# AdaLN block with gated attention and a table-coded FFN: row load, statistics and bias add in another order

**Trace summary.** How to read it: one execution, slowest core, us unless ns; L and a number is a source line. 1 busy time by engine, 2 the same in 40 slices (tenths; PEclk the granted TensorE clock), 3 DMA queues, 4 the chain that set the end, 5 groups by cost and what they waited for, 6 DMA issues and landing times.

```text
span 1008.2 us, 12879 instructions
## 1 busy us (share of the span) xinstructions
PE 924.3 (92%) x4364; PEld 431.8 (43%) x4364; DVE 597.6 (59%) x1379; ACT 432.1 (43%) x652; POOL 137.1 (14%) x127
## 2 busy tenths in 40 slices
PE   4948668868999999999999999999999999999998
PEld 1324334333444444444444444444444444444443
DVE  5988989994899983338988863322223332222312
ACT  2475757468877742256255233312223331222200
POOL 3011202033333321122022001100000110000000
PEclk9969788989999999999999999999999999999999
DMA  8658365720000032240533314230000212000001
GB/s 283 189 125 230 99 193 167 236 78 32 22 21 26 15 136 84 92 136 13 167 72 98 81 47 194 74 104 0 0 0 1 73 42 95 0 0 0 11 32 42
DMA packets 33738, 83.44 MB, mean 83 GB/s; under 512 B 2848, under 2 KB 2976, under 8 KB 30624
## 3 DMA queue, kind: packets, MB, share of 16 engines
q1 hardware_dynamic: 32544, 74.54, 22.4%
q0 software_dynamic: 1152, 8.39, 4.5%
HBM read 64.04 MB, written 18.87 MB: 82 GB/s over the span
## 4 chain that ended last, share of the span: by engine, by line
PE 68%; DVE 16%; ACT 6%; issue 5%; DMA 5%; SPq 0%; POOL 0%; DVEq 0%; ACTq 0%
PE ps L1211 33%; PE ps L1247 22%; PE ps L1200 4%; DMA xa<-x_dram 4%; PE ps L1178 3%; DVE hid L846 3%; DVE st L765 2%; PE ps L1166 2%; PE ps L1223 2%; DVE R L832 1%; ACT xa L493 1%; ACT w_all L555 1%; ACT h L503 1%; PE ps L1258 1%; DMA w_all<-wmod_dram 1%
## 5 line engine op out<-in xcount | busy, mean ns | idle before, releaser
L1211 PE MATMUL ps<-h,w_all 128*128 128x512 f16 x1920 | 416.5, 379 | 3.3 <-ACT w_all L555 2.5
L1211 PEld LDWEIGHTS ps<-h,w_all 128*128 (+1 forms) x1920 | 187.7, 98 | 229.5 <-ACT w_all L555 3.0
L1247 PE MATMUL ps<-w_all,hid 128*128 128x512 f16 x1056 | 229.7, 379 | 0.4 <-DVE w_all L1093 0.4
L1247 PEld LDWEIGHTS ps<-w_all,hid 128*128 128x128 f16 x1056 | 103.3, 98 | 123.9 <-issue 0.9
L889 DVE SCALAR_TENSOR_TENSOR hd<-ps,col,sg 128x512 f32<-128x512 f32 x80 | 59.9, 749 | 128.7 <-ACT sg L525 128.3
L525 ACT ACTIVATE sg<-ps,col 128x512 f32<-128x512 f32 x80 | 54.8, 685 | 170.6 <-PE ps L1211 170.3
L914 DVE SCALAR_TENSOR_TENSOR hd<-ps,col,gbB 128x512 f32<-128x512 f32 x32 | 24.0, 751 | 140.5 <-PE ps L1247 140.1
L493 ACT ACTIVATE xa<-xa,ln_sb 128x512 f32<-128x512 f32 x60 | 44.0, 805 | 125.9 <-DVE ln_sb L775 125.9
L1200 PE MATMUL ps<-hid,w_all 128*128 128x512 f16 x352 | 89.1, 415 | 8.1 <-DVE hid L846 8.0
L540 ACT ACTIVATE hid<-hd 128x512 f16<-128x512 f32 (+1 forms) x88 | 55.0, 628 | 85.7 <-DVE hd L889 69.7
L1178 PE MATMUL ps<-WQ,work 128*128 128x512 f16 x384 | 85.4, 379 | 6.3 <-DVE work L794 3.2
(11 more groups left out here) (116 smaller groups left out, 766.1 us busy)
## 6 DMA issues: line engine op xcount, KB each, us to landing
R<-x_dram SPq DMA_DIRECT2D x16, 1024.0 KB, 6.9
xa<-x_dram SPq DMA_DIRECT2D x14, 1024.0 KB, 5.6
hid<-idx_dram SPq DMA_DIRECT2D x44, 256.0 KB, 5.5
R<-bias_dram POOLq DMA_DIRECT2D x8, 1024.0 KB, 9.0
out_dram<-R SPq DMA_DIRECT2D x32, 256.0 KB, 2.2
x_dram<-R SPq DMA_DIRECT2D x7, 1024.0 KB, 5.1
w_all<-wmod_dram SPq DMA_DIRECT2D x6, 1024.0 KB, 13.2
h<-idx_dram SPq DMA_DIRECT2D x11, 256.0 KB, 2.6
```

The source lines that it names most:

```text
L1211: ins = nc.tensor.matmul(bank(GU[2 * s + t]), W[wp][:, bass.ds(at, P)], h2[hp][:, s, k], start=(k == 0 and i == 0), stop=(k == K - 1 and i ...
L1247: ins = nc.tensor.matmul(bank(QY[par]), hid[hp][:, bass.ds(at, P)], W[wp][:, w_at:w_at + BLK], start=(j == 0 and i == 0), stop=(j == J - 1 ...
```

**Timings so far.**

| | us |
|---|---|
| median of 3 runs (lowest, highest) | 1008.93 (1008.84, 1010.18) |
| the profiled execution, its own time | 1010.04 |
| its span in the profile | 1008.2 |
| TensorE busy (matmul) | 924.3 |
| VectorE busy | 597.6 |
| ScalarE busy | 432.1 |
| GpSimd busy | 137.1 |

**Task.**

```python
mod = (_silu(c) @ wmod).reshape(2, 6, 1, -1)
sa, ca, ga, sb, cb, gb = (mod[:, i] for i in range(6))
ga = (2 * (ga >= 0) - 1) * jnp.maximum(jnp.abs(ga), 0.25)       # gb alike
h = _layernorm(x) * (1 + ca) + sa
Q = jax.nn.relu(rope_rotate(h @ W_Q))                           # first 64 features rotated
H = jnp.tanh(Q + hh_b)
out = group_norm_rows(H.reshape(-1, 512), gn_weight, gn_bias)   # 32 groups of 16
out = jnp.swapaxes(out.reshape(2, 2048, 512), -2, -1).reshape(2, 2048, 512)
x = x + ga * out
h = _layernorm(x) * (1 + cb) + sb
gate, up = h @ lut[gate_idx].T, h @ lut[up_idx].T               # lut has 16 entries, 1376 hidden units
x = x + gb * ((silu(gate) * up) @ lut[down_idx].T)
```

**Change tried.** Three pieces of order, all in the attention of batch 0. On the SyncE queue, the load of rows q + 2 is issued at the end of step q, ahead of the wait for the residual of block q and of its store; it stood behind both, at the head of step q + 1. On VectorE, in the first block, the last `rope_relu` and the statistics of the second block come ahead of the centring of tile 1; on ScalarE, in that block, the last tanh and the normalisation of the second block come ahead of the square of tile 1, and `make_bias(0)` moves behind the first `summed_out`. On GpSimd, the low parts of the second block come ahead of the first bias add.

```diff
@@ SyncE queue
             for q in range(NB):
-                if 0 < q < NB - 1:
-                    load_x(x_toks[0, q + 1], q + 1)
                 if q + 1 < NB:
                     reach(sp, x2_out, 16 * q)
                     load_rows((q + 1) % 2, rows_of_block(0, q + 1))
...
                 for w in range(AHEAD * (q + 1) + (q == 0), AHEAD * (q + 2) - last):
                     load_idx(w, w % 2)
+                if q + 2 < NB:
+                    load_x(x_toks[0, q + 2], q + 2)
                 for s in ((), (SB,), (CB, GB), ())[q]:
                     load_mod(s)
                 if not last:
@@ GpSimd
-            for q in range(NB - 1):
+            for q in range(1, NB):
+                split_lo(q, hq[0], hq[1])
+                if q == 1:
+                    add_bias_rows(0, 0)
                 add_bias_rows(q, 0)
-                split_lo(q + 1, hq[0], hq[1])
-            add_bias_rows(NB - 1, 0)
@@ ScalarE, attn_block
                 tanh(q, 1); square(q, 0); tanh(q, 2)
                 if q == 0:
                     half_idx(w + 3, 1)
-                square(q, 1)
-                if q == 0:
                     tanh(q, 3)
+                    norm(q + 1)
+                    square(q, 1)
+                    summed_out(w, 0)
                     act.wait_ge(row_ready, 1)
                     make_bias(0)
-                if not last:
-                    norm(q + 1)
-                if q:
+                else:
+                    square(q, 1)
+                    if not last:
+                        norm(q + 1)
                     tanh(q, 3)
-                summed_out(w, 0)
+                    summed_out(w, 0)
                 square(q, 2); square(q, 3)
@@ VectorE, attn_block
                     center(q, 0)
                     rope_relu(q, q, 2)
                     masks(w + 1, 1)
+                    rope_relu(q, q, 3)
+                    stats(q + 1)
                     center(q, 1)
-                    rope_relu(q, q, 3)
                 else:
                     masks(w + 1, 1)
                     rope_relu(q, q, 0); rope_relu(q, q, 1); center(q, 0); rope_relu(q, q, 2); center(q, 1)
-                if not last:
+                if q and not last:
                     stats(q + 1)
```

**Predicted.** In the first attention stretch no engine is full; one dependent chain of VectorE, ScalarE, TensorE and transfer waits sets the time. Plus 7 less 3.5, plus half a microsecond for DMA sharing, gave 1012.9 us, range 1007.5 to 1017.0.

**After the run.** Change in run time: +0.98%.

The changed kernel took 1019.47 us (median of 4 runs, 1017.75 to 1020.27) beside 1009.17 us for the kernel before on the same chip: a ratio of 1.0098, 95% interval 1.0081 to 1.0116. The profiled execution has a span of 1017.5 us where the kernel before had 1008.2, plus 9.3.

What follows compares the result with a forecast made beforehand.

Steps and rivals of the forecast that it cites:

- this wait: First attention stretch: the first block's residual waits for the first bias add, now issued behind the low parts; some 7 us.
- the end of the low parts near 76 us: GpSimd, second block: an estimate of when the low parts end and the first bias add can go out.
- a slower kernel: Whole kernel: 1012.9 us predicted; chances 0.68 slower, 0.19 within 0.2%, 0.13 faster.
- the size of the wait: First block's residual: low parts end near 76, 9.3 us more gives 85.3, so it starts some 7 us late.
- half a microsecond to the row load: First attention stretch: half a microsecond added for the early row load sharing the DMA engines with the bias add.
- outer case: First block's residual: if the bias add takes 12.7 us to land, it starts some 10 us late.
- the gain of 3.5 us: VectorE's idle of 1.21 and 2.28 us before the third and fourth blocks' statistics vanishes as rows load earlier.
- The rival outcome: First block: the add lands in time, 3.5 us and about a microsecond of earlier statistics remain, 1004.4 us; chance of faster 0.13.

**Why the prediction was right in its direction and wrong in its size.**

**The main cause.** The change puts the first bias add on GpSimd behind the low parts of the second block. It went out at 76.5 us instead of 59.2 and landed at 88.6, and the residual of the first block, which cannot start without it, started at 88.65 instead of 78.31: 10.3 us late. This move alone, made in the kernel before, cost 0.47% (0.30 to 0.63) with the same wait, 5.8 us long. That is about half of the whole loss of 0.98% (0.81 to 1.16). A good part of the rest comes with the early row load, which flew beside the late add: with the load put back behind the residual, 0.53% (0.36 to 0.70) remained, though the two profiled executions lie only 1.7 us apart (1017.5 and 1015.8 us). With the add ahead of the low parts and the bias rows made early, and the rest of the change kept, the kernel took 0.28% less than before (0.13 to 0.43). Putting the add first while the bias rows were still made late still lost 0.48% (0.31 to 0.64): the add then waited until 68.7 us for the stored bias rows, and held up the low parts. So the two moves have to go back together.

**What was right.** The prediction named this wait, put the end of the low parts near 76 us (they ended at 76.56), and forecast a slower kernel.

**Step one that failed: the size of the wait.** It took 9.3 us for the add's flight, a residual 7 us late, and gave half a microsecond to the row load sharing the DMA engines; 10 us late was its outer case. The add flew 12.1 us. With the row load put back behind the residual it flew 8.6 us and the residual started at 84.75. So the sharing cost 3.5 us of flight, on the very transfer that the core was waiting for (the other 0.4 us at the residual is a start of the add that much earlier in that profile). The early load turned from a gain into a loss: alone it gave a ratio of 0.9981 (0.9971 to 0.9991) to the kernel before, but beside the late add the kernel with it stood at 1.0098 (1.0081 to 1.0116), and without it at 1.0053 (1.0036 to 1.0070). The Trainium skill, "DMA: Bandwidth & Descriptors", section "Issuing engines are not separate DMA queues", says that transfers started by different engines run on the same 16 DMA engines and interleave. The trace agrees: add and row load issued within half a microsecond took 12.1 and 18.2 us, against 8.6 and 7.5 with the load put back behind the residual.

**Step two: the gain of 3.5 us did not come off whole.** The prediction took VectorE's two idle times for rows, 1.21 and 2.28 us, as gains that stay. Between the start of a residual and the next statistics there were 14.12 us (78.31 to 92.43) and 15.32 us (121.48 to 136.80) before, and 15.29 (88.65 to 103.94) and 12.95 (132.40 to 145.35) after. The second gain came in full, 2.37 us. In the first place 1.17 us were lost although the wait was gone: TensorE had stood still for 11 us, its clock had fallen (mean granted clock 0.60 from 78 to 94 us, 1.00 before), and the transposes and the projection behind it took 1.97 and 12.36 us instead of 1.31 and 10.52, with VectorE waiting for them (0.55 us for the transposes, where it had waited for none, and 2.1 us in two waits for the projection, as against 0.4 us in one).

**Step three: the first FFN products.** From 250 us on the prediction expected nothing. The profile has the FFN's first 480 gate and up products at 105.47 us instead of 103.79, with a granted clock of 0.87 instead of 1.00 in their first 12.7 us. This 1.68 us is in the profiles of the changed kernel and of two others (the add alone put first again, and the row load alone put back), in all three of which the bias rows were made late, and not in the other five, the kernel before among them. In the same three, TensorE had run at 2.4 GHz throughout in the 23.6 us before (granted clock 1.00, against 0.93 in the other five), and stood still there for 1.33 us, waiting for a mask of VectorE, which it did in none of the others. Why the clock is low in the products, and what the bias rows have to do with it, was not settled.

**The sum by the profile.** Against the kernel before, the first residual starts 10.34 us later. To the next statistics this grows by 1.17; from these to the second residual it shrinks by 0.59 (29.05 to 28.46 us), to the next statistics by 2.37, and to the third residual by 0.58; to the start of the FFN nothing more comes: plus 7.95 us there (249.67 to 257.62). The first FFN products add 1.68; about 0.3 us comes back until the end, plus 9.3. The forecast had plus 7 less 3.5 plus 0.5.

**The rival outcome.** The prediction let a microsecond of earlier statistics count if the add came in time. It doesn't: with the early statistics and the add in time, the residual of the first block began at 78.34 us, as against 78.31. VectorE still has to do the centring and the sums that the statistics overtook, and one of these sums waits 0.28 us for a square that ScalarE now makes behind the normalisation. So the masks behind them start no earlier (59.87 us, 59.50 before), and neither does the affine (66.27 us, 65.95 before), as ScalarE has work ahead of it that waits 1.15 us for these masks.

**What to carry to other kernels.**

Before a transfer is moved behind other work, take its issue and its landing time, and the start of what waits for it: this add had about 10 us to spare (68.5 to 78.31) and was moved by 17.3. When a second transfer is issued earlier, look at what else is then in flight: a load that was worth 2 us alone cost time when it shared the DMA engines with the transfer on the critical path. And an order on one engine that depends on an order on another (here the making of the bias rows, and their add) should be tried together: with either put back alone, about half of the loss or more was left.

**What was unexpected of the hardware.**

GpSimd did not begin a subtraction until 11.4 to 12.1 us after it had issued a bias add, even when the inputs were ready: 59.19 to 71.27 us in the kernel before, 59.34 to 71.48 with the early load alone, 68.67 to 80.08 with the add first and the bias rows made late. A second add was not held in this way: it went out within the 2.20 us that the pair of issues took at 76.52. What GpSimd does in the meantime is not shown.

Part of what is won without that hold is lost again, since the subtractions then meet VectorE's work. The last step of the reciprocal square root and the scale behind it, before and then after (VectorE's timeline):

```profile
68.46 0.29 DVE L753 SCALAR_TENSOR_TENSOR gs<-gs 128x128 f32<-128x128 f32 x1
68.79 0.29 DVE L821 TENSOR_TENSOR gs<-gs,vec 128x128 f32<-128x128 f32 x1
```

```profile
69.64 1.13 DVE L756 SCALAR_TENSOR_TENSOR gs<-gs 128x128 f32<-128x128 f32 x1
70.81 1.13 DVE L824 TENSOR_TENSOR gs<-gs,vec 128x128 f32<-128x128 f32 x1
```

Each took 0.84 us more while GpSimd subtracted (69.44 to 71.78 us). The Trainium skill, "SBUF — State Buffer", section "SBUF: two separate sides", says that VectorE with two inputs in SBUF and a GpSimd instruction that reads SBUF lock each other out for a whole instruction. The trace agrees in kind, with 1.13 us instead of 0.29.
